# Edge groups of seven tiles in place of eight in a graph-network layer, with 64-column one-hots and an earlier sum of x and h

## The chip, the cores and the metric

One core of a Trainium2 chip runs the program. The metric is the device time of one execution in microseconds, as the median of several runs. TensorE is called PE below, VectorE DVE, ScalarE ACT, GpSimd POOL, and SyncE SP; the last one only issues transfers here.

## What is computed

6250 nodes have 96 features each; 106250 edges are sorted by their destination.

```python
h = jnp.maximum(_layernorm(x, axis=-1), 0.0)
msg = jax.nn.relu(h[src] + edge_attr)
aggr = jax.ops.segment_sum(msg, dst, num_segments=6250)
t = h + aggr
t = jax.nn.relu(t @ W1 + b1) @ W2 + b2
out = x + (h + jax.nn.relu(t))
```

## The kernel before

**Groups.** The edges are cut into groups of `EG` = 8 tiles of 128 edges. There are `NF` = 103 full groups and a last one of `RT` = 6 tiles, `NG` = 104 in all, and a tail of 10 edges. Four sets of buffers (`NS` = 4) are taken in turn: group g = 4i + s has set s and belongs to round i.

**Rows of h.** Each tile needs h at its 128 sources. `PG` = 7 tiles of a group are gathered by POOL with one indirect DMA each (L449) from a table of h in HBM. The eighth tile is fetched by PE from group `FG` = 4 on, in `fetch_rows` (L1110): h lies in SBUF as a bf16 table in three parts, and 49 matmuls with a one-hot `choose` as weights sum its rows into `row_ps`. DVE makes `choose` in two halves (L832, `choose_rows`) from the sources that SP loads as `src_all`; the half may be written once `fetched` says that the fetch before has read it. DVE adds the three parts up (L843).

**Messages.** DVE adds the rows to the edge features in pairs of tiles (`ADD` = 2, L863), ACT takes the relu (L552) and makes the one-hot `pick` of destinations relative to the group's first node, `WIN` = 80 columns wide (L543, L547). PE multiplies message and one-hot for each tile in `window` (L1077), and DVE adds the 96x80 result at the group's place in `sums` (`add_window`, L880). If a group's nodes spanned `WIN` or more, code at the end would do all of it again in another way.

**Order on the engines.** It is written out by hand. On PE group g's turn is `fetch_rows(g + 1)`, then `window(g)`. On DVE it is `choose_rows(g + 1)`, the sum of the fetched parts of g, the adds of g, and `add_window(g - 1)`. On SP it is the load of indices (after `summed`, that is, after the buffer's last adds), of `src_all`, and of edge features (after `multiplied`, the last window of that set).

**Blocks of the two layers.** 24 blocks of 256 nodes (`NJ`) and a tail of 106 nodes go through the two layers. From round `LAG` = 3 on, each round also does one block: PE's first layer (L1132) ahead of window s = 2, ACT's relu (L616), PE's second layer (L1139) between the last fetch of the round and `window(3)`, and DVE's `finish_block` (L907) at the end of the round. `EARLY` = `ROUNDS` - `LAG` = 22 blocks are done so, and two after the last group. A block may only be done early when the windows behind it have all been added; code at the end would repeat the layers if this had not been so.

**x + h.** `finish_block` needs x + h in node order. DVE adds h to `xk` in seven pieces of `XB` = 7 columns of 96 (L921), one after each of the groups 5 to 11. Then SP stores `xk` to HBM (L385), waits for it, and loads it again in the other layout (L387, L388). In SP's program this lies ahead of the loads of group 15 (`load_group(LAG * NS + NS - 1, ...)`). DVE waits for `xh_in` ahead of the rounds with blocks.

Of the kernel before, what the change touches and what calls it, by code (L numbers as in the profile page):

```python
# [23 lines left out]
ALU = mybir.AluOpType  # L24
# [4 lines left out]
def gnn_kernel(nc, x, src, dst, edge_attr, W1, b1, W2, b2, out):  # L29
    N, D = x.shape  # L30
    E = src.shape[0]
    P = 128
    EPS = 1e-5

    EG = 8
    GE = EG * P
    PG = EG - 1
    GPE = PG * P
# [4 lines left out]
    TE = E - E1  # L43
    NG = NF + 1
    assert 0 < TE <= P and NG <= P and PG <= 2 * RT < 2 * PG
    WIN = 80
    NS = 4
    FIRST = 0
    ROUNDS = (NG - 1) // NS
# [2 lines left out]
    FR = 2  # L52
    FG = 4
# [9 lines left out]
    NT = N - NM  # L63
    NB = -(-N // WIN)


    FB = 2
    ADD = 2
    CB = 5
    XB = 7  # L70
    LAG = 3
    EARLY = ROUNDS - LAG
    AJ = 8
    assert LAG * NS - (NS + 1) == -(-(-(-N // P)) // XB)
    assert NM + P == P * (-(-N // P))
    assert 0 < NT <= P and NJ % 4 == 0 and NJ - 2 <= EARLY < NJ

    TK = -(-N // P)
# [25 lines left out]
    with ExitStack() as ctx:  # L104
        def sb(name, shape, dt=F32):
            return ctx.enter_context(nc.sbuf_tensor(name, shape, dt))
# [4 lines left out]
        def sem(name):  # L111
            return ctx.enter_context(nc.semaphore(name))
# [11 lines left out]
        xk = sb("xk", [P, TK * D])  # L124
        hk = sb("hk", [P, TK * D])
# [10 lines left out]
        eps = sb("eps", [P, 1])  # L136
        sums = sb("sums", [D, N + WIN])
        w1 = sb("w1", [D, D])
# [13 lines left out]
        span = sb("span", [NG, 1])  # L152
        relT = sb("relT", [P, NG, EG])
        less_rel = sb("less_rel", [P, NG, EG])
        tail_src = sb("tail_src", [TE, 1], I32)
# [14 lines left out]
        bases = sb("bases", [1, NG + 1], I32)  # L170
        node_id = sb("node_id", [P, WIN])
        block_id = sb("block_id", [P, WIN])

# [7 lines left out]

        idx = [sb(f"idx{s}", [P, EG], I32) for s in range(NS)]
        hsrc = [sb(f"hsrc{s}", [P, EG * D]) for s in range(NS)]
        msg = [sb(f"msg{s}", [P, EG * D]) for s in range(NS)]

        t_hsrc = sb("t_hsrc", [TE, D])
        t_msg = sb("t_msg", [TE, D])
        t_pick = sb("t_pick", [TE, WIN])
        e_stats = [sb(f"e_stats{s}", [P, EG, 6]) for s in range(NS)]
# [4 lines left out]
        e_shift = [sb(f"e_shift{s}", [P, EG]) for s in range(NS)]  # L194
        pick = [sb(f"pick{s}", [P, EG, WIN]) for s in range(NS)]

# [31 lines left out]
        xh_done = sem("xh_done")  # L228
# [35 lines left out]
        chosen = [sem(f"chosen{b}") for b in range(2)]  # L264
# [41 lines left out]
        def landed(s, rnd):  # L306

            if isinstance(rnd, int) and rnd < late[s]:
                return 16 * EG * (rnd + 1)
            return 16 * late[s] + 16 * PG * (rnd + 1)  # L310
# [5 lines left out]
        def _(sp):  # L316
            def load_idx(g, s, rnd):
                if rnd is not FIRST:
                    sp.wait_ge(summed[s], rnd)
                sp.dma_start(idx[s][:, 0:PG], src_main[:, bass.ds(g, 1), :]).then_inc(idx_in[s], 16)  # L320
                if isinstance(g, int) and g < FG:
                    sp.dma_start(idx[s][:, PG:EG], src_last[:, g, :]).then_inc(idx_last[s], 16)

            def load_src_all(g, s):

                sp.dma_start(src_all[s][:, :], src_groups[bass.ds(g, 1), GPE:GE].broadcast_to([P, P])
                             ).then_inc(src_all_in[s], 16)

            def load_attr(g, s, rnd):
                if rnd is not FIRST:  # L330
                    sp.wait_ge(multiplied[s], rnd)
                sp.dma_start(msg[s][:, 0:PG * D], e_main[:, bass.ds(g, 1), :]).then_inc(attr_in[s], 16)
                sp.dma_start(msg[s][:, PG * D:EG * D], e_last[:, bass.ds(g, 1), :]).then_inc(attr_in[s], 16)
# [9 lines left out]
            def load_group(g, s, rnd):  # L343
                load_idx(g, s, rnd)
                if not isinstance(g, int) or g >= FG:
                    load_src_all(g, s)
                load_attr(g, s, rnd)
# [30 lines left out]
                load_src_all(NS + s, s)  # L378
            for s in range(NS):
                load_attr(NS + s, s, 1)  # L380
            for g in range(FR * NS, LAG * NS + NS - 1):
                load_group(g, g % NS, g // NS)

            sp.wait_ge(xh_done, 1)
            sp.dma_start(xh_table, xk[:, :]).then_inc(xh_stored, 16)  # L385
            sp.wait_ge(xh_stored, 16)
            sp.dma_start(xm, xh_main).then_inc(xh_in, 16)  # L387
            sp.dma_start(xt[0:NT, :], xh_rows[NM:N, :]).then_inc(xh_in, 16)  # L388
            load_group(LAG * NS + NS - 1, NS - 1, LAG)

            with sp.Fori(LAG + 1, ROUNDS) as i:
                for s in range(NS):
                    load_group(i * NS + s, s, i)
                store_block(i - (LAG + 1), i - LAG)
            for s in range(PEELED - 1):
# [10 lines left out]
            with sp.If(is_outside == 1):  # L406
                sp.wait_ge(out_ready, NJ + 1)
                with sp.Fori(1, NF + 1) as nth:
                    g = bass.ds(nth - 1, 1)
# [253 lines left out]
        def _(dve):  # L663
# [43 lines left out]
            for b, (k0, k1) in enumerate(batches):  # L707
# [3 lines left out]
                for k in range(k0, k1):  # L711
                    last = nc.vector.bn_stats(stats[:, k, :], xk[:, k * D:(k + 1) * D])
# [22 lines left out]
            def sum_rows(s):  # L735

                dve.wait_ge(e_std_done[s], 1)
                row_scale(e_mean[s][:, :], e_rstd[s][:, :], e_shift[s][:, :], e_scale_done[s])
                rows = hsrc[s][:, :].rearrange("p (j d) -> p j d", d=D)
                dve.wait_ge(e_scale_done[s], 1)  # L740
                if s:
                    dve.wait_ge(e_scaled[s - 1], 1)
                scale_rows(rows, rows, e_rstd[s][:, :], e_shift[s][:, :], e_rstd_ps, e_shift_ps, e_scaled[s])
                dve.wait_ge(attr_in[s], 32)
                dve.wait_ge(e_scaled[s], 1)
                for j in range(0, EG, ADD):
                    part = slice(j * D, (j + ADD) * D)
                    last = nc.vector.scalar_tensor_tensor(msg[s][:, part], hsrc[s][:, part], 0.0, msg[s][:, part],
                                                          ALU.max, ALU.add)
                last.then_inc(summed[s], 1)  # L750
# [85 lines left out]
            def group(g, s, rnd, last=False):  # L836

                fetches = not last and (not isinstance(g, int) or g >= FG)
                if not last and (not isinstance(g, int) or FG <= g + 1 < NF):
                    choose_rows(g + 1, (s + 1) % NS, rnd + (s + 1) // NS)  # L840
                if fetches:
                    dve.wait_ge(fetched[1], g - (FG - 1))
                    nc.vector.tensor_reduce(hsrc[s][:, PG * D:EG * D],  # L843
                                            row_ps[s % 2][:, 0:PARTS * D].rearrange("p (c d) -> p d c", c=PARTS),
                                            AX.X, ALU.add).then_inc(rows_summed, 1)
                    dve.wait_ge(rows_summed, g - (FG - 1))
                dve.wait_ge(attr_in[s], 32 * (rnd + 1))
                if last:
                    for n, (j0, j1) in enumerate(last_steps):
                        if n:  # L850
                            add_window(g - 1, s - 1, rnd)
                            dve.wait_ge(last_gathered, 16 * (RT - j0))
                        else:
                            dve.wait_ge(gathered[s], landed(s, rnd - 1) + 16 * j1)
                        part = slice(j0 * D, j1 * D)
                        nc.vector.tensor_tensor(msg[s][:, part], msg[s][:, part], hsrc[s][:, part], ALU.add
                                                ).then_inc(summed[s], 1)
                    return
                else:
                    dve.wait_ge(gathered[s], landed(s, rnd))  # L860
                    for j in range(0, EG, ADD):
                        part = slice(j * D, (j + ADD) * D)
                        added_up = nc.vector.tensor_tensor(msg[s][:, part], msg[s][:, part], hsrc[s][:, part],  # L863
                                                           ALU.add)
                    added_up.then_inc(summed[s], 1)
                if rnd is not FIRST:
                    add_window(g - 1, (s - 1) % NS, rnd if s > 0 else rnd - 1)
# [45 lines left out]
                nc.vector.scalar_tensor_tensor(out_t[0:NT, :], y_ps[NJ % 2][0:NT, 0:D], 0.0, xt[0:NT, :],  # L913
                                               ALU.max, ALU.add).then_inc(out_ready, 1)

            group(NS, 0, 1)
            for g in range(NS + 1, LAG * NS):
                group(g, g % NS, g // NS)
                n = g - (NS + 1)
                part = slice(n * XB * D, min((n + 1) * XB, TK) * D)  # L920
                last = nc.vector.tensor_tensor(xk[:, part], xk[:, part], hk[:, part], ALU.add)  # L921
            last.then_inc(xh_done, 1)
            dve.wait_ge(chosen[1], LAG * NS - FG)

            dve.wait_ge(xh_in, 32)
            dve.wait_ge(h_stored, 32)
# [326 lines left out]
```

## Time and profile before

| | us |
|---|---|
| median of 3 runs | 955.88 (955.67 to 957.05) |
| the profiled execution, its own time | 954.89 |
| its span | 953.1 |
| mean granted clock of PE | 0.95 |

| engine | busy us | share |
|---|---|---|
| PE | 823.5 | 86% |
| POOL | 701.4 | 74% |
| DVE | 631.4 | 66% |
| ACT | 420.3 | 44% |

The own time is the span and 1.8 us around it. The busy shares are means over stages that are limited in different ways: a start of some 80 us, two rounds without blocks, a pause at 142 to 161 us, rounds with blocks up to 449 us in which the chain that ended last runs over PE, and rounds after it in which it runs over POOL. "Issue" on POOL is the time between one gather's end and the next one's start.

### The profile page before, as it was taken

The numbers are of one execution on the slowest core, as the hardware profiler recorded it, in microseconds if no ns is written. First come the engines' busy times: TensorE is split into PE (matmuls) and PEld (weight loads), VectorE is DVE, ScalarE is ACT, GpSimd is POOL, SyncE is SP. The second block draws the span as 40 slices with busy tenths as digits, with TensorE's granted clock in tenths as the row PEclk, the third lists the DMA queues.
The fourth block names the chain that finished last, engine by engine and source line by source line (L and its number), as shares of the span: only waits on it lengthen the run. The fifth ranks groups of instructions, "written<-read, shape, count | busy, mean of one in ns | idle before, by whom it ended". The sixth has DMA issues, their size and how long they took to land.

```text
span 953.1 us, 20265 instructions
## 1 busy us (share of the span) xinstructions
PE 823.5 (86%) x6751; PEld 663.9 (70%) x6751; DVE 631.4 (66%) x1228; ACT 420.3 (44%) x1113; POOL 701.4 (74%) x742
## 2 busy tenths in 40 slices
PE   0478992999999999999999999998998998999984
PEld 0256871877777787787778778776776776777773
DVE  6986862676676676667767666666666666666751
ACT  4874441534443444453444443344344334434432
POOL 6676774777777777777777777777777777777773
PEclk9988995999999999999999999999999999999995
DMA  8424455443444443444444434443443344344321
GB/s 218 142 46 124 97 176 166 101 95 89 97 102 99 101 91 90 101 99 98 97 105 96 94 97 95 101 101 80 100 102 84 96 102 98 83 100 101 86 68 32
DMA packets 91512, 96.44 MB, mean 101 GB/s; under 512 B 46796, under 2 KB 65870, under 8 KB 90853
## 3 DMA queue, kind: packets, MB, share of 16 engines
q1 hardware_dynamic: 67470, 58.61, 21.8%
q0 software_dynamic: 23424, 35.98, 19.4%
q10 hardware_dynamic: 598, 1.60, 0.7%
q8 instruction: 10, 0.16, 0.1%
q14 instruction: 10, 0.08, 0.0%
HBM read 88.90 MB, written 7.22 MB: 101 GB/s over the span
## 4 chain that ended last, share of the span: by engine, by line
POOL 37%; PE 28%; issue 16%; DVE 3%; DMA 0%; POOLq 0%; DVEq 0%; ACT 0%; SPq 0%
POOL hsrc L449 37%; PE row_ps L1110 23%; PE win_ps L1077 4%; DVE choose L832 2%; PE tr_ps L1132 1%; PE y_ps L1139 0%; DVE src_off L824 0%; DMA hsrc<-h_rows,idx 0%; DMA idx<-src 0%; DVE const_ps L827 0%; POOLq L104 0%; POOLq L477 0%; DVEq L927 0%; PE row_ps L1139 0%; DVE xk L921 0%
## 5 line engine op out<-in xcount | busy, mean ns | idle before, releaser
L449 POOL DMA_INDIRECT hsrc<-h_rows,idx x707 | 675.8, 956 | 229.3 <-issue 209.1
L1110 PE MATMUL row_ps<-table,choose 128*128 128x288 bf16 x4851 | 634.7, 293 | 55.5 <-DVE choose L832 55.2
L1110 PEld LDWEIGHTS row_ps<-table,choose 128*128 128x128 bf16 x4851 | 480.7, 100 | 189.6 <-DVE choose L832 57.8
L832 DVE TENSOR_TENSOR choose<-col_ids,const_ps 128x3200 bf16<-128x3200 bf16 x198 | 349.2, 1786 | 70.7 <-PE row_ps L1110 65.9
L552 ACT ACTIVATE msg<-msg 128x768 f32<-128x768 f32 x103 | 86.8, 843 | 485.7 <-DVE msg L863 485.7
L543 ACT ACTIVATE pick<-node_id,less_rel 128x80 f32<-128x80 f32 x830 | 218.9, 346 | 0.0
L863 DVE TENSOR_TENSOR msg<-msg,hsrc 128x192 f32<-128x192 f32 x400 | 117.4, 354 | 131.1 <-DMA hsrc<-h_rows,idx 127.0
L1077 PE MATMUL win_ps<-pick,msg 128*96 128x80 f32 x1660 | 160.5, 250 | 27.5 <-ACT msg L552 24.7
L1077 PEld LDWEIGHTS win_ps<-pick,msg 128*96 128x96 f32 x1660 | 153.6, 167 | 39.8 <-issue 34.5
L547 ACT ACTIVATE pick<-pick 128x640 f32<-128x640 f32 x104 | 76.5, 736 | 3.3
L907 DVE SCALAR_TENSOR_TENSOR hk<-y_ps,xk 128x192 f32 (+1 forms) x23 | 8.2, 358 | 62.6 <-PE y_ps L1139 62.6
L843 DVE TENSOR_REDUCE hsrc<-row_ps 128x96 f32<-128x288 f32 x99 | 44.6, 451 | 0.0
L824 DVE TENSOR_SCALAR src_off<-src_all,row 128x128 bf16<-128x128 int32 x99 | 27.6, 279 | 24.2 <-issue 21.4
L1032 PE MATMUL row_ps<-hk,ident 128*128 128x480 f32 (+1 forms) x14 | 9.3, 752 | 39.4 <-ACT table L568 34.4
L1032 PEld LDWEIGHTS row_ps<-hk,ident 128*128 128x128 f32 x14 | 3.0, 245 | 41.3 <-issue 36.3
L460 POOL DMA_INDIRECT hsrc<-x,idx x24 | 23.2, 968 | 9.0 <-issue 7.0
L880 DVE TENSOR_TENSOR sums<-sums,win_ps 96x80 f32 x104 | 23.6, 227 | 8.7 <-PE win_ps L1077 7.8
L827 DVE COPY const_ps<-src_off 128x64 int32<-128x64 int32 x99 | 22.6, 228 | 3.4
L1132 PE MATMUL tr_ps<-sums,w 96*96 (+1 forms) x48 | 16.2, 423 | 2.5 <-DVE sums L880 2.5
L616 ACT ACTIVATE act<-tr_ps,b1c 96x256 f32<-96x256 f32 (+1 forms) x25 | 11.4, 458 | 14.0 <-PE tr_ps L1132 12.3
L1139 PE MATMUL y_ps<-w2b,act 97*128 97x96 f32 x92 | 13.9, 274 | 0.0
L1139 PEld LDWEIGHTS y_ps<-w2b,act 97*128 97x128 f32 x92 | 12.8, 197 | 1.0 <-ACT act L616 0.5
(123 smaller groups left out, 149.1 us busy)
## 6 DMA issues: line engine op xcount, KB each, us to landing
msg<-edge_attr SPq DMA_DIRECT2D x103, 336.0 KB
hsrc<-h_rows,idx POOLq DMA_INDIRECT x707, 2.4
src_all<-src SPq DMA_DIRECT2D x99, 64.0 KB, 3.0
msg<-edge_attr SPq DMA_DIRECT2D x103, 48.0 KB
xh_rows<-xk SPq DMA_DIRECT2D x1, 2352.0 KB, 9.6
xk<-xh_rows SPq DMA_DIRECT2D x1, 2304.0 KB
out<-hk SPq DMA_DIRECT2D x24, 96.0 KB
idx<-src SPq DMA_DIRECT2D x103, 3.5 KB
```

The lines of the kernel that those rows point to most:

```text
L449: nc.gpsimd.indirect_dma_start(out=hsrc_s[:, j * D:(j + 1) * D], out_offset=None, in_=h_rows, in_offset=bass.IndirectOffsetOnAxis(ap=idx_s ...
L543: last = nc.scalar.activation(pick[s][:, j, :], node_id[:, :], ACT.Abs, bias=less_rel[:, bass.ds(g, 1), j])
L547: nc.scalar.activation(pick[s][:, 0:tiles, :], pick[s][:, 0:tiles, :], ACT.Relu, bias=1.0, scale=-1.0).then_inc(picked[s], 1)
L552: nc.scalar.activation(msg[s][:, :], msg[s][:, :], ACT.Relu).then_inc(relu_done[s], 1)
L824: nc.vector.tensor_scalar(src_off[:, :], src_all[s][:, :], row0[:, 0:1], None, ALU.subtract).then_inc(src_off_ready, 1)
L832: nc.vector.tensor_tensor(choose[:, k0:k1, :], col_ids[:, k0:k1, :], src_ps.unsqueeze(1).broadcast_to([P, k1 - k0, P]), ALU.is_equal).then ...
L843: nc.vector.tensor_reduce(hsrc[s][:, PG * D:EG * D], row_ps[s % 2][:, 0:PARTS * D].rearrange("p (c d) -> p d c", c=PARTS), AX.X, ALU.add). ...
L863: added_up = nc.vector.tensor_tensor(msg[s][:, part], msg[s][:, part], hsrc[s][:, part], ALU.add)
L1077: last = nc.tensor.matmul(win_ps[s % 2][0:D, 0:WIN], msg[s][:, j * D:(j + 1) * D], pick[s][:, j, :], start=(j == 0), stop=(j == tiles - 1))
L1110: last = nc.tensor.matmul(row_ps[s % 2][:, 0:PARTS * D], choose[:, k, :], table[:, k, :, :].rearrange("p c d -> p (c d)"), start=(k == 0), ...
L1132: nc.tensor.matmul(tr_ps[k][0:D, 0:BN], w1[:, :], blocks[:, bass.ds(j, 1), :, :].rearrange("f j t p -> f (j t) p"), start=True, stop=True) ...
L1139: last = nc.tensor.matmul(y_ps[k][:, t * D:(t + 1) * D], act1[k][:, t * P:(t + 1) * P], w2b[:, :], start=True, stop=True)
```

## The change

`EG` becomes 7: six tiles of a group are gathered and one is fetched. That makes `NF` = 118 full groups, `RT` = 4, `NG` = 119 and `ROUNDS` = 29. `WIN` becomes 64; the widest group of these inputs spans 57 nodes, so the code for wider ones isn't entered. `LAG` becomes 6, so that 23 blocks are done in the rounds 6 to 28 and one at the end. The sum of x and h is made in five pieces of ten columns after the groups 4 to 8, and SP stores it after the loads of group 12 and loads it again after those of group 15. The last pair of DVE's adds has one tile.

```diff
-    EG = 8
+    EG = 7
...
-    WIN = 80
+    WIN = 64
...
-    XB = 7
-    LAG = 3
+    XB = 10
+    XG = 5
+    XR = FR + 1
+    LAG = 6
...
-            for g in range(FR * NS, LAG * NS + NS - 1):
+            for g in range(FR * NS, XR * NS + 1):
                 load_group(g, g % NS, g // NS)
-
             sp.wait_ge(xh_done, 1)
             sp.dma_start(xh_table, xk[:, :]).then_inc(xh_stored, 16)
+            for g in range(XR * NS + 1, XR * NS + NS):
+                load_group(g, g % NS, g // NS)
             sp.wait_ge(xh_stored, 16)
             sp.dma_start(xm, xh_main).then_inc(xh_in, 16)
             sp.dma_start(xt[0:NT, :], xh_rows[NM:N, :]).then_inc(xh_in, 16)
-            load_group(LAG * NS + NS - 1, NS - 1, LAG)
+            if LAG > XR:
+                with sp.Fori(XR + 1, LAG + 1) as i:
+                    for s in range(NS):
+                        load_group(i * NS + s, s, i)
...
                     for j in range(0, EG, ADD):
-                        part = slice(j * D, (j + ADD) * D)
+                        part = slice(j * D, min(j + ADD, EG) * D)
...
-            group(NS, 0, 1)
-            for g in range(NS + 1, LAG * NS):
+            for g in range(NS, XR * NS):
                 group(g, g % NS, g // NS)
-                n = g - (NS + 1)
-                part = slice(n * XB * D, min((n + 1) * XB, TK) * D)
-                last = nc.vector.tensor_tensor(xk[:, part], xk[:, part], hk[:, part], ALU.add)
-            last.then_inc(xh_done, 1)
-            dve.wait_ge(chosen[1], LAG * NS - FG)
+                n = g - NS
+                if n < XG:
+                    part = slice(n * XB * D, min((n + 1) * XB, TK) * D)
+                    summed_xh = nc.vector.tensor_tensor(xk[:, part], xk[:, part], hk[:, part], ALU.add)
+                    if n == XG - 1:
+                        summed_xh.then_inc(xh_done, 1)
+            dve.wait_ge(chosen[1], XR * NS - FG)
+            if LAG > XR:
+                with dve.Fori(XR, LAG) as i:
+                    for s in range(NS):
+                        group(i * NS + s, s, i)
 
             dve.wait_ge(xh_in, 32)
```

**SP, around the store and the load of x + h.** `idx` are the indices of the gathers, `src_all` the sources of the fetched tile, `msg` the edge features. Before, from the loads of group 14 to those of group 15:

```order
L320 DMA idx<-src 128x7
L326 DMA src_all<-src 128x128
L332 DMA msg<-edge_attr 128x672
L333 DMA msg<-edge_attr 128x96
L385 DMA xh_rows<-xk 128x4704
L387 DMA xk<-xh_rows 128x24x192
L388 DMA xt<-xh_rows 106x96
L320 DMA idx<-src 128x7
L326 DMA src_all<-src 128x128
```

With the change, from the end of group 12's loads over those of group 13:

```order
L335 DMA msg<-edge_attr 128x96
L386 DMA xh_rows<-xk 128x4704
L322 DMA idx<-src 128x6
L328 DMA src_all<-src 128x128
L334 DMA msg<-edge_attr 128x576
L335 DMA msg<-edge_attr 128x96
```

Behind the same four rows for group 14, which are left out, come those of group 15 and the load back:

```order
L322 DMA idx<-src 128x6
L328 DMA src_all<-src 128x128
L334 DMA msg<-edge_attr 128x576
L335 DMA msg<-edge_attr 128x96
L390 DMA xk<-xh_rows 128x24x192
L391 DMA xt<-xh_rows 106x96
L393 UNCONDITIONAL_BRANCH
```

The store has moved ahead of the loads of three groups, and these lie between it and the load back. The branch is the start of the loop with the loads of group 16 and later.

**PE, one round with a block** (`row_ps` is the fetch, `win_ps` the window, `tr_ps` and `y_ps` the two layers). Before:

```order
L1110 MATMUL row_ps<-table,choose 128x288 x49
L1132 ISA
L1132 MATMUL tr_ps<-sums,w 96x256
L1077 MATMUL win_ps<-pick,msg 96x80 x8
L1108 REGISTER_ALU
L1110 MATMUL row_ps<-table,choose 128x288 x49
L1137 REGISTER_ALU
L1139 MATMUL y_ps<-w2b,act_0 128x96 x2
L1077 MATMUL win_ps<-pick,msg 96x80 x8
```

With the change:

```order
L1121 MATMUL row_ps<-table,choose 128x288 x49
L1143 ISA
L1143 MATMUL tr_ps<-sums,w 96x256
L1088 MATMUL win_ps<-pick,msg 96x64 x7
L1119 REGISTER_ALU
L1121 MATMUL row_ps<-table,choose 128x288 x49
L1148 REGISTER_ALU
L1150 MATMUL y_ps<-w2b,act_0 128x96 x2
L1088 MATMUL win_ps<-pick,msg 96x64 x7
```

The order is the same; each window has seven matmuls with 64 columns, and each fetch has its 49 matmuls as before.

## Rows read from the trace of the kernel before

**Rows 1.** The page: busy time by engine, and the last chain by engine.

```profile
PE 823.5 (86%) x6751; PEld 663.9 (70%) x6751; DVE 631.4 (66%) x1228; ACT 420.3 (44%) x1113; POOL 701.4 (74%) x742
...
POOL 37%; PE 28%; issue 16%; DVE 3%; DMA 0%; POOLq 0%; DVEq 0%; ACT 0%; SPq 0%
```

**Rows 2.** The chain of waits over one round (start us, us, what).

```profile
398.80 7.85 PE row_ps L1110 x49
406.65 1.34 PE win_ps L1077 x16
...
421.34 0.46 PE tr_ps L1132 x2
...
423.14 6.00 PE row_ps L1110 x49
429.15 0.43 PE y_ps L1139 x4
...
432.79 1.42 PE row_ps L1110 x9
```

**Rows 3.** Groups of instructions by line: POOL's gathers (busy, mean ns, idle before).

```profile
L449 POOL DMA_INDIRECT hsrc<-h_rows,idx x707 | 675.8, 956 | 229.3 <-issue 209.1 <-DMA idx<-src 17.9 <-DMA h_rows<-hk 2.4
```

**Rows 4.** The timeline at the end of that round: DVE's way to the next fetch.

```profile
429.75 0.36 DVE L907 SCALAR_TENSOR_TENSOR hk<-y_ps,xk 128x192 f32 x1 [4.90 <-PE y_ps L1139]
...
430.92 3.48 DVE L832 TENSOR_TENSOR choose<-col_ids,const_ps 128x3200 bf16<-128x3200 bf16 x2
432.79 3.58 PE L1110 MATMUL row_ps<-table,choose 128*128 128x288 bf16 x18 [1.88 <-DVE choose L832]
```

**Rows 5.** Stretches of that idle time and after it, then single rounds (PEclk third from the end).

```profile
430.90:432.80 1.90, 0.02 (x2) 0.01 (x1) 1.88 (x2) 0.00 (x0) 1.29 (x3) 1.00 0.52 99
434.80:436.80 2.00, 2.00 (x10) 1.30 (x9) 1.77 (x7) 0.54 (x1) 1.47 (x2) 0.50 0.19 40
...
397.00:431.00 34.00, 32.11 (x266) 26.21 (x266) 23.15 (x42) 14.85 (x41) 25.75 (x27) 0.95 0.42 96
...
501.20:536.30 35.10, 33.22 (x291) 27.66 (x289) 25.68 (x49) 16.34 (x45) 26.54 (x29) 1.00 0.39 94
```

**Rows 6.** The timeline at the store and the load back of x + h.

```profile
137.40 0.33 SPq L385 DMA_DIRECT2D xh_rows<-xk  x1
...
147.44 4.32 SPq L388 DMA_DIRECT2D xt<-xh_rows  x1
...
158.38 0.28 DVE L824 TENSOR_SCALAR src_off<-src_all,row 128x128 bf16<-128x128 int32 x1 [21.02 <-issue]
...
160.95 7.71 PE L1110 MATMUL row_ps<-table,choose 128*128 128x288 bf16 x49 [19.16 <-DVE choose L832]
```

**Rows 7.** The page's DMA issues (KB each, us to landing): the store of x + h.

```profile
xh_rows<-xk SPq DMA_DIRECT2D x1, 2352.0 KB, 9.6
```

**Rows 8.** The timeline of the start: DVE's first group, and PE's fetch of group 6.

```profile
30.57 1.37 DVE L730 BATCH_NORM_STATS2 e_stats<-hsrc 128x6 f32<-128x96 f32 x8
...
33.64 1.22 DVE L756 TENSOR_REDUCE base<-dstf 104x1 f32<-104x1024 f32 x1
...
90.20 6.17 PE L1110 MATMUL row_ps<-table,choose 128*128 128x288 bf16 x49
```

**Rows 9.** The timeline: matmuls with 96-column weights, 128 and 80 moving columns.

```profile
39.20 0.60 PE L1043 MATMUL win_ps<-ident,hk 128*96 128x128 f32 x4
39.64 0.60 PE L1043 MATMUL y_ps<-ident,hk 128*96 128x128 f32 x4
...
413.83 1.51 PE L1077 MATMUL win_ps<-pick,msg 128*96 128x80 f32 x16
```

**Rows 10.** The timeline at the end: DVE's last addition of a window, and the last store's issue.

```profile
944.63 0.23 DVE L880 TENSOR_TENSOR sums<-sums,win_ps 96x80 f32 x1 [1.91 <-PE win_ps L1077]
...
950.45 0.30 SPq L355 DMA_DIRECT2D out<-out_t  x1
```

**Rows 11.** Groups by line: ACT's relu of a group of eight tiles.

```profile
L552 ACT ACTIVATE msg<-msg 128x768 f32<-128x768 f32 x103 | 86.8, 843 | 485.7 <-DVE msg L863 485.7
```

More of the change, by code:

```diff
@@ L69, in gnn_kernel @@
     CB = 5
-    XB = 7
-    LAG = 3
+    XB = 10
+    XG = 5
+    XR = FR + 1
+    LAG = 6
     EARLY = ROUNDS - LAG
     AJ = 8
-    assert LAG * NS - (NS + 1) == -(-(-(-N // P)) // XB)
+    assert XG == -(-(-(-N // P)) // XB) and XG <= NS + 1 and LAG >= XR
     assert NM + P == P * (-(-N // P))
@@ L861, in group @@
                     for j in range(0, EG, ADD):
-                        part = slice(j * D, (j + ADD) * D)
+                        part = slice(j * D, min(j + ADD, EG) * D)
                         added_up = nc.vector.tensor_tensor(msg[s][:, part], msg[s][:, part], hsrc[s][:, part],
```

## The prediction

> **What bounds the kernel now.** I read the page first, then the chain of waits, then the timeline at the places where the chain changes engine. PE has most busy time, POOL is next, yet the chain lies on POOL for 37% and on PE for 28% [rows 1]: the bound changes within the run, so I take it stage by stage.
>
> From 161 us to about 449 us the chain is a repeating round on PE [rows 2]: a fetch in 7.85 us, three in 6.00, windows of 1.345 (16 matmuls each, as every product of f32 is two), 0.46 for the first layer, and then 3.64 us from the end of the last fetch (429.15) to the start of the next (432.79). Sum: 7.85 + 3 x 6.00 + 3 x 1.345 + 0.46 + 3.64 = 33.98 us, which is the distance of 398.80 and 432.79. The 3.64 us are not PE's work: `finish_block` waits for the second layer, and only behind it does DVE work on the sources and `choose` [rows 4]. The second layer and `window(3)` lie beside that way, and PE then idles 1.88 us. After that idle time the granted clock goes from 1.00 (2.4 GHz) to 0.50 (1.2 GHz) [rows 5], which is what makes the first fetch 1.85 us longer.
>
> POOL needs 956 ns for a gather and, by 209.1 us of issue over 707 gathers, 296 between two [rows 3]: 1.252 us each, 28 x 1.252 = 35.1 us a round. That is above 33.98, so POOL's lead runs out and from 449 us the rounds last 35.1 us. The two engines are close, and this change shifts work from POOL to PE.
>
> Between the two lies a pause. SP stores x + h at 137.40, loads it back with 4.32 us in which its queue is blocked at 147.44, and the sources of the next group come behind that; DVE had waited 21.02 us, PE 19.16 [rows 6].
>
> **The change, part by part.** I build the new path from PE's starts, in the trace's own span.
>
> *Number of fetches.* There are 118 - 4 = 114 fetches in place of 103 - 4 = 99, each with the same 49 matmuls. 15 x 6.00 = 90 us more of PE's work. Gathers fall from 732 to 717: 15 x 1.252 = 18.8 us less for POOL. This is the main term.
>
> *Windows.* The number of tiles stays 830, so seven in a window in place of eight. 16 matmuls take 1.345, 84 ns each. With the same 96-column weights, four with 128 moving columns start 0.44 us after the four before them, 110 ns each [rows 9]. Were time proportional to the moving columns, 80 would take 69 ns, and they take 84: a part doesn't shrink with columns. So a window is 14 x 84 = 1.18 us at the most, and 14 x 67 = 0.94 if 64 columns are proportional to 80. I take 1.18, as the comparison with 128 shows a floor near 84.
>
> The Trainium skill (TensorE: Matmul & The Clock Gate, section "LDWEIGHTS (loading the stationary operand)") has a weight load last P / 1.2 ns for P weight columns, whatever moves past. By its figure 96 columns give an estimate of 80 ns, the floor that the 84 ns hint at; by it the narrower one-hot gains nothing on PE, which speaks against that part of the change.
>
> *A round with a block.* The 3.64 us stay, as none of DVE's steps there changes its shape; the shorter window beside them only makes PE idle 0.17 longer. Without a fall of the clock a round is 4 x 6.00 + 3 x 1.18 + 0.46 + 3.64 = 31.64; with one it is 33.49. POOL needs 24 x 1.252 = 30.1, so PE is the bound in every round. How often does the clock fall? In the seven rounds from 193 to 431 us it did each time (0.95 over the round), in the thirteen from 431 to 887 us five times [rows 5] (the last of the seven and one of the thirteen, at 1.00, stand there): 12 of 20. A new period puts the idle time elsewhere from round to round, as in the second stretch. I take six in ten, 32.75 us a round. Bounds: 31.64 and 33.49.
>
> *Rounds without a block.* PE's turn is 6.00 + 1.18 = 7.18; POOL's is 6 x 1.252 = 7.52, but POOL is three groups ahead there. Over 19 groups it loses 19 x 0.34 = 6.5 us of that lead, which holds until the rounds with blocks give it back.
>
> *The sum of x and h.* Pieces of 960 in place of 672 elements a partition; they lie behind `add_window`, where DVE has spare time beside a 6.00 us fetch. No cost. If DVE were late, the next `choose` and so the fetch would be. The pause of rows 6 goes: the store lies ahead of three groups' loads and the load back ahead of group 16's, some 3 turns before anything needs them. What may be late next is group 13's indices behind the store (9.6 us to its landing [rows 7]) and group 16's behind the load back (4.32 us and its landing). POOL's lead should hide them: 0, bounds 0 and +10.
>
> *Start.* DVE's work on the three groups of x shrinks by one eighth. Statistics of 1.37, two scalings of about 1 and the adds of some 1.2 make 4.4 us, so 0.55 a group and 1.7 in all; the passes over 1024 destinations, of which the longest are 1.22, lose some 0.4 [rows 8]. With 2.0 us less, the fetch of group 6, at 90.20 before [rows 8], starts at 88.2.
>
> *End.* From the end of the fetch of group 117: its sum 0.45, adds 1.0, relu 0.74 (seven eighths of 0.84 [rows 11]), window 1.2, then the last group's adds, relu, window and addition 2.6, together 6.0. Before, 8.5 us lay between the last addition (944.63) and the span's end (953.1) [rows 10], with two blocks and the tail; one block less takes off 1.2. So 13.3.
>
> **Sum.** 88.2 + 19 x 7.18 (groups 6 to 24) = 224.6. The first round with a block has no idle time ahead of it: 31.6, 256.2. 22 more at 32.75: 976.7. The fetch of group 117: 6.00 + 0.6 x 1.85 = 7.1, 983.8. End 13.3: 997.1. The own time is 1.8 above the span and the median of the runs 1.0 above that own time: 999.9, so I say 999.5, 4.6% slower than 955.88. As a check by differences: +90 of fetches, -19 of the pause, -15 of what POOL made PE wait for in 13.5 rounds (1.1 each), and small terms.
>
> **The rivals.**
>
> *POOL stays the bound and the kernel is faster.* The second half of the chain is all POOL's, and PE's pure work in a new round is 4 x 6.00 + 4 x 1.18 + 0.89 = 29.6, under POOL's 30.1. If DVE's way through `finish_block` no longer opened a gap, and the clock stayed up, the rounds would last 30.1: 224.6 + 23 x 30.1 + 6 + 13.3 = 936, 939 as a median, 1.8% faster. It decides when the 3.64 us shrink by 1.6 or more. Against it: nothing of the change touches that way. Chance 0.03.
>
> *Windows go by their columns.* At 0.94 a window the path loses 0.24 x (19 + 69) = 21 us: 979. If the clock also never fell, 22.6 x 1.11 = 25 us less: 954, no change to slightly faster. For it: no row has 64 columns. Against it: the 84 against 110 ns. Chances 0.09 and 0.02.
>
> *The clock.* It never or rarely falls: 974. It falls in nearly every round: 1016. Chances 0.10 and 0.10.
>
> *The pause moves.* The store and the load back delay indices by more than POOL's lead, and PE waits up to 10 us in the rounds 3 to 5: 1010. For it: SP's queue was blocked by these transfers before. Against it: the distance. Chance 0.07.
>
> *The change doesn't do what it says.* A group wider than 64, or a block ahead of its windows, would start the repeated work and cost hundreds of us. The destinations of these inputs span 57 at most, and each early block's nodes lie at least 74 before its windows. No chance worth a number.
>
> **How the numbers follow.** The forecast has 0.59, with its own range of 988 to 1011. 972 to 1016 takes in the clock's bounds, the moved pause and the narrow windows, and leaves out some 0.1. A measurement of this kernel tells 0.2% from no change. Faster: 0.04 (POOL, and half of the last window case). Within 0.2%: 0.01. Slower: 0.95.
>
> **What would show it.** In the new profile the chain should lie on PE for most of the span and hardly on POOL; POOL should wait for indices in most rounds. The pause of 19 us is gone. A round with a block lasts 31.6 or 33.5 us, with 3.64 between fetches at its end. A window's 14 matmuls take 1.18 us. The forecast is wrong if PE's fetches begin less than 31.6 us apart by round, if the chain runs over POOL, or if PE waits for `choose` elsewhere than at the end of a round.

## The result, and the profile after

| | before | after |
|---|---|---|
| median, us | 956.46 (4 runs, 955.67 to 959.10) | 1002.8 (4 runs, 1000.82 to 1004.41) |
| ratio | 1 | 1.0482 (95% interval 1.0463 to 1.0501) |
| span of the profiled execution, us | 953.1 | 1002.1 |

The change makes the kernel 4.8% slower. 999.5 us was forecast, with a range of 972 to 1016.

The page of the changed kernel, its busy times and the chain that ended last by engine, answers to [rows 1]:

```profile
PE 901.8 (90%) x7485; PEld 735.0 (73%) x7485; DVE 709.9 (71%) x1373; ACT 405.5 (40%) x1143; POOL 690.4 (69%) x727
...
PE 86%; DVE 9%; ACT 2%; issue 1%; DMA 1%; DVEq 1%; SPq 0%
```

POOL had 37% of the chain and has left it; PE has 86%, and DVE's 9% contain its step at the end of each round. PE's busy time rose by 78 us. The 15 fetches more are 90 us of it; against them stands a mean granted clock of 0.964 in place of 0.948, by these two numbers and the spans an estimate of some 14 us less. What POOL waited for ahead of its gathers, to be held against [rows 3]:

```profile
POOL hsrc L455 <- issue: 200.6, 653, 0.7
POOL hsrc L455 <- DMA idx<-src: 67.2, 41, 9.5
```

The numbers are us in total, times, and the longest. 67.2 us go to indices, where [rows 3] had 17.9: POOL is ahead and stands before buffers that PE and DVE have not given back.

The chain of waits over one round with a block (start us, us, what), as [rows 2]:

```profile
389.33 7.85 PE row_ps L1121 x49
397.18 1.16 PE win_ps L1088 x14
398.34 6.00 PE row_ps L1121 x49
404.34 1.16 PE win_ps L1088 x14
405.50 6.00 PE row_ps L1121 x49
411.50 0.45 PE tr_ps L1143 x2
411.95 1.16 PE win_ps L1088 x14
413.12 6.00 PE row_ps L1121 x49
419.12 0.43 PE y_ps L1150 x4
...
420.78 1.83 DVE choose L838
...
422.66 6.18 PE row_ps L1121 x49
```

A fetch costs 6.00 as before, a window 1.16. From the end of the fourth fetch (419.12) to the next one's start (422.66) lie 3.54 us. The round, from one first fetch to the next, takes 33.33. The next fetch begins at full clock and takes 6.18. The stretches between such first fetches, the first three and the last of 22 (length; busy us of PE, PEld, DVE, ACT, POOL; clock third from the end), as in [rows 5]:

```profile
258.86:290.77 31.91, 29.71 (x259) 24.71 (x259) 23.02 (x42) 12.51 (x37) 24.29 (x26) 1.00 0.41 97
290.77:324.10 33.33, 31.38 (x259) 25.49 (x259) 22.82 (x42) 12.52 (x37) 25.10 (x28) 0.95 0.40 89
324.10:357.67 33.57, 31.38 (x259) 25.46 (x259) 22.99 (x42) 12.51 (x37) 25.64 (x27) 0.95 0.41 95
...
948.63:981.84 33.21, 31.38 (x258) 25.49 (x259) 22.64 (x42) 12.52 (x37) 17.22 (x19) 0.95 0.28 70
```

Eight of the 22 rounds stay at 1.00 and take 31.66 to 31.91; fourteen show 0.95 and take 33.21 to 33.57. The mean is 722.98 / 22 = 32.86.

The timeline where x + h is stored and loaded back, as [rows 6]:

```profile
120.77 0.43 SPq L386 DMA_DIRECT2D xh_rows<-xk  x1
122.02 0.33 SPq L322 DMA_DIRECT2D idx<-src  x1
...
131.86 0.95 POOL L455 DMA_INDIRECT hsrc<-h_rows,idx  x1 [3.50 <-DMA idx<-src]
...
142.74 4.48 SPq L391 DMA_DIRECT2D xt<-xh_rows  x1
```

SP's queue is blocked for 4.48 us, much as before, and POOL waits 3.50 us for the indices that were issued behind the store: 9.8 us lie between their issue and the gather, where it was 2.4 one group earlier (114.85 to 117.24). PE goes on through all of it: from 91.24 to 227.34 its chain has 19 fetches and windows in 136.1 us, 7.16 each. The pause of 19 us is gone.

### The profile page after: what moved, and what is told of

Its sections match the earlier page's. It is cut to its first block, busy times and chain, and to the rows that moved or that the text cites. A ratio compares the mean times of both kernels' runs of the same rounds, so it can differ in the third digit from the quotient of the medians.

```text
span 1002.1 us, 22399 instructions
## 1 busy us (share of the span) xinstructions
PE 901.8 (90%) x7485; PEld 735.0 (73%) x7485; DVE 709.9 (71%) x1373; ACT 405.5 (40%) x1143; POOL 690.4 (69%) x727
## 4 chain that ended last, share of the span: by engine, by line
PE 86%; DVE 9%; ACT 2%; issue 1%; DMA 1%; DVEq 1%; SPq 0%
PE row_ps L1121 71%; PE win_ps L1088 11%; DVE choose L838 4%; PE tr_ps L1143 1%; DVE src_off L830 1%; PE y_ps L1150 1%; DMA xk<-x 1%; DVE stats L718 1%; DVE const_ps L833 1%; PE row_ps L1043 1%; DVE table L786 0%; ACT sums L587 0%; ACT hk L542 0%; ACT hk L538 0%; DVEq L938 0%
## 5 line engine op out<-in xcount | busy, mean ns | idle before, releaser
L1121 PE MATMUL row_ps<-table,choose 128*128 128x288 bf16 x5586 | 730.3, 293 | 50.9 <-DVE choose L838 50.9
L1121 PEld LDWEIGHTS row_ps<-table,choose 128*128 128x128 bf16 x5586 | 555.8, 101 | 201.2 <-DVE choose L838 52.2
L838 DVE TENSOR_TENSOR choose<-col_ids,const_ps 128x3200 bf16<-128x3200 bf16 x228 | 405.4, 1787 | 130.4 <-PE row_ps L1121 123.1
L558 ACT ACTIVATE msg<-msg 128x672 f32<-128x672 f32 x118 | 90.0, 763 | 525.9 <-DVE msg L869 525.9
L549 ACT ACTIVATE pick<-node_id,less_rel 128x64 f32<-128x64 f32 x830 | 209.3, 333 | 0.0
L1088 PE MATMUL win_ps<-pick,msg 128*96 128x64 f32 x1660 | 158.5, 247 | 4.2 <-ACT msg L558 3.3
L913 DVE SCALAR_TENSOR_TENSOR hk<-y_ps,xk 128x192 f32 x23 | 8.2, 358 | 110.9 <-PE y_ps L1150 110.9
L553 ACT ACTIVATE pick<-pick 128x448 f32<-128x448 f32 (+1 forms) x119 | 68.5, 575 | 3.8
L830 DVE TENSOR_SCALAR src_off<-src_all,row 128x128 bf16<-128x128 int32 x114 | 37.0, 325 | 1.6 <-issue 0.7
L886 DVE TENSOR_TENSOR sums<-sums,win_ps 96x64 f32 x119 | 25.3, 212 | 12.0 <-PE win_ps L1088 10.7
```

The source lines that it names most:

```text
L549: last = nc.scalar.activation(pick[s][:, j, :], node_id[:, :], ACT.Abs, bias=less_rel[:, bass.ds(g, 1), j])
L553: nc.scalar.activation(pick[s][:, 0:tiles, :], pick[s][:, 0:tiles, :], ACT.Relu, bias=1.0, scale=-1.0).then_inc(picked[s], 1)
L558: nc.scalar.activation(msg[s][:, :], msg[s][:, :], ACT.Relu).then_inc(relu_done[s], 1)
L830: nc.vector.tensor_scalar(src_off[:, :], src_all[s][:, :], row0[:, 0:1], None, ALU.subtract).then_inc(src_off_ready, 1)
L838: nc.vector.tensor_tensor(choose[:, k0:k1, :], col_ids[:, k0:k1, :], src_ps.unsqueeze(1).broadcast_to([P, k1 - k0, P]), ALU.is_equal).then ...
L1088: last = nc.tensor.matmul(win_ps[s % 2][0:D, 0:WIN], msg[s][:, j * D:(j + 1) * D], pick[s][:, j, :], start=(j == 0), stop=(j == tiles - 1))
```

## The experiments

The times are medians of several runs, each ratio against the kernel before on the same chip (955.69 us for the first four, 957.83 for the other four).

**1. The block's last step a group later.** If the 3.64 us between two fetches [rows 2, 4] are DVE's way through `finish_block`, it is enough to do that step behind the first group of the next round.

```diff
-            with dve.Fori(LAG, ROUNDS) as i:
-                for s in range(NS):
-                    group(i * NS + s, s, i)
-                finish_block(i - LAG, 0, i - (LAG - 1))
+            for s in range(NS):
+                group(LAG * NS + s, s, LAG)
+            with dve.Fori(LAG + 1, ROUNDS) as i:
+                group(i * NS, 0, i)
+                finish_block(i - (LAG + 1), 0, i - LAG)
+                for s in range(1, NS):
+                    group(i * NS + s, s, i)
             for s in range(PEELED):
                 group(ROUNDS * NS + s, s, ROUNDS, last=s == PEELED - 1)
+                if s == 0:
+                    finish_block(EARLY - 1, 0, EARLY)
```

> The changed kernel, with the block's last step on VectorE put behind the first group of the next round, so that choose for the next fetch no longer waits for the second layer. My theory (TensorE bounds every round, and 3.64 us of a round are VectorE's way through that step): TensorE's round falls to 4 x 7.16 + 0.46 + 0.43 = 29.5 us, below the 30.1 us of GpSimd's 24 gathers, so the rounds become bound by gathers at 30.1 and the time falls by 22 x (32.86 - 30.05) = 62 us or a little more, to 936 to 944 us. Rival (the 3.64 us are something else, such as the loop's own overhead): 995 or more.

Measured: 943.49 us (941.13 to 944.24), ratio 0.9875 (0.9851 to 0.9899). This is 59 us below the changed kernel and 1.2% below the kernel before. The page's last chain by engine, and then two stretches (columns as above):

```profile
POOL 48%; PE 25%; issue 18%; DVE 4%; ACT 2%; DMA 1%; POOLq 1%; SPq 0%; DVEq 0%
```

```profile
300.00:601.00 301.00, 300.06 (x2610) 249.64 (x2608) 227.98 (x415) 124.71 (x370) 227.85 (x241) 1.00 0.42 98
601.00:901.00 300.00, 296.86 (x2565) 245.69 (x2564) 225.21 (x409) 124.19 (x370) 227.45 (x239) 1.00 0.41 97
```

PE is busy 99.3% of these 601 us, the clock stays at 1.00, and POOL does 480 gathers, one in 1.252 us. In the whole run PE waits 5.8 us for `choose` where it was 50.9. Both engines are full at once, and the chain goes over to the gathers. DVE's loop is still there with 22 turns, so it wasn't the loop's own overhead.

**2. The same edit in the kernel before.** The diff is the same, on the old file.

> The kernel before, with the same edit. My theory: its second half is bound by 28 gathers a round, and its first half only used up the lead that the pause had given GpSimd, so the edit is worth next to nothing: 950 to 956 us. Rival (the wait in the round costs wherever it stands): 22 rounds of 2 to 4 us less, 880 to 910 us.

Measured: 954.17 us (10 runs, 952.29 to 955.29), ratio 0.9976 (0.9960 to 0.9993). An edit that is worth 59 us with seven tiles is worth 1.5 to 2.3 us with eight. The wait of 4.90 us in [rows 4] is there with seven tiles too (4.77 us ahead of `finish_block` in the round above). What differs is what bounds the kernel: POOL has 55% of the last chain in this run and PE 6%.

**3. Only the early sum of x and h.** Eight tiles, 80 columns, blocks from round 3 on, and the load back ahead of group 14's loads.

```diff
-    EG = 7
+    EG = 8
...
-    WIN = 64
+    WIN = 80
...
-    LAG = 6
+    LAG = 3
...
             for g in range(XR * NS + 1, XR * NS + NS):
                 load_group(g, g % NS, g // NS)
-            sp.wait_ge(xh_stored, 16)
-            sp.dma_start(xm, xh_main).then_inc(xh_in, 16)
-            sp.dma_start(xt[0:NT, :], xh_rows[NM:N, :]).then_inc(xh_in, 16)
+                if g == XR * NS + 1:
+                    sp.wait_ge(xh_stored, 16)
+                    sp.dma_start(xm, xh_main).then_inc(xh_in, 16)
+                    sp.dma_start(xt[0:NT, :], xh_rows[NM:N, :]).then_inc(xh_in, 16)
```

> The changed kernel with groups of eight tiles, 80 columns and blocks from round 3 on, so that of the change only the early sum of x and h is left (with the load back ahead of the loads of group 14). My theory: the pause of 19 us goes from TensorE's path, but GpSimd idled only 9.3 us in it and bounds the rest, so 944 to 949 us. Rival (the pause counts in full): 935 us. If the load back is itself waited for, up to 955.

Measured: 948.42 us (945.83 to 950.17), ratio 0.9915 (0.9885 to 0.9944). PE's wait at this place, in the timeline:

```profile
149.50 7.77 PE L1122 MATMUL row_ps<-table,choose 128*128 128x288 bf16 x49 [4.33 <-DVE choose L839]
```

4.33 us in place of 19.16 [rows 6]: 15 us of the pause are gone, and 7.3 us of them reach the end. In the old pause POOL had idled for 9.27 us:

```profile
159.06 0.95 POOL L449 DMA_INDIRECT hsrc<-h_rows,idx  x1 [9.27 <-DMA idx<-src]
```

Its waits for indices fall from 17.9 us [rows 3] to 10.2 in all, which is about what the kernel gains. So this half of the change is a gain of 0.9% by itself.

**4. 80 columns again.**

```diff
-    WIN = 64
+    WIN = 80
```

> The changed kernel with one-hot columns for 80 nodes in place of 64. My theory (the weights of 96 columns set the time of these matmuls, 84 ns each): the same time within 3 us, 1000 to 1005, and a window's 14 matmuls in 1.18 us on the chain in place of 1.16. Rival (64 columns made them faster): 14 x 17 ns in each of 88 windows on the path, 21 us more.

Measured: 1001.1 us (1000.06 to 1001.64), ratio 1.0471 (1.0445 to 1.0497), against 1002.8 and 1.0482: no difference beyond the intervals. The chain of waits:

```profile
396.39 1.17 PE win_ps L1088 x14
397.56 6.00 PE row_ps L1121 x49
```

A window takes 1.17 us with 80 columns, 84 ns a matmul, and 1.16 with 64, 83 ns. The Trainium skill (TensorE: Matmul & The Clock Gate, section "LDWEIGHTS (loading the stationary operand)") sets a load of P weight columns at P / 1.2 ns, which makes an estimate of 80 ns for 96 columns; by that rule the trace agrees. The second layer's matmuls in the chain above bear it out: they have 128 weight columns and 96 moving ones, and four take 0.43 us, 107 ns each. By moving columns alone they would take 83, going by the 110 ns for 128 moving columns [rows 9]. What the 64 columns do save is on ACT: its busy time is 427.6 us with 80 and 405.5 with 64, which is beside the path.

**5. The idle time filled.** 14 matmuls at the end of each round; nobody reads their result.

```diff
                     window(s, i)
+                for k in range(14):
+                    nc.tensor.matmul(tr_ps[1][:, 0:PARTS * D], ident_less[:, :],
+                                     table[:, k, :, :].rearrange("p c d -> p (c d)"), start=True, stop=True)
```

> The changed kernel with 14 matmuls more (1.7 us at the full clock) at the end of each round with a block, whose result nobody reads; they lie in the 2.0 to 2.2 us in which TensorE idles before the next fetch. My theory (the idle time is what makes the clock fall, in some 13 of 22 rounds, at 1.6 us each): the granted clock stays up in the rounds, and the time falls by 18 to 22 us, to 980 to 985. Rival (the clock falls for another reason, or the gap is longer than the fill): no change, or up to 5 us more where the filling runs at the low clock and delays the fetch.

Measured: 977.38 us (975.75 to 980.46), ratio 1.0221 (1.0189 to 1.0253), 25 us below the changed kernel, which is more than the 18 to 22 that I expected. PE's timeline at the end of a round, and the stretch of that round:

```profile
411.74 1.88 PE L1184 MATMUL tr_ps<-table,ident_less 128*128 128x288 bf16 x14
413.86 6.18 PE L1121 MATMUL row_ps<-table,choose 128*128 128x288 bf16 x49 [0.24 <-DVE choose L838]
```

```profile
413.86:445.55 31.69, 31.42 (x273) 25.91 (x273) 22.80 (x42) 12.52 (x37) 23.80 (x26) 1.00 0.42 93
```

The next fetch still waits for `choose`, but at a granted clock of 1.00. The 21 rounds from 255.31 to 922.38 all begin with a fetch of 6.17 or 6.18 us, and take 31.77 on the mean in place of 32.86: 22 x 1.09 = 24 us. Work without any use makes the kernel faster by what the low clock cost.

**6 and 7. Shorter fetches.** 45, then 37 of the 49 matmuls; the rows of h in the last columns of the table are left out, so the output is not that of the layer. The diff is that for 45; for 37 it has 12 in place of 4.

```diff
-                    for k in range(k0, k1):
+                    for k in range(k0, min(k1, TK - 4)):
...
-                                                start=(k == 0), stop=(k == TK - 1))
+                                                start=(k == 0), stop=(k == TK - 4 - 1))
```

> The changed kernel with 45 of the 49 matmuls of each fetch; the last four columns of the table are left out, so the rows of those nodes are missing from the fetched tiles. My theory (TensorE bounds all rounds, so each fetch counts in full): 114 x 4 x 0.1225 = 56 us less, 945 to 950. The round is then 32.86 - 1.96 = 30.9 us, just above the gathers' 30.1. Rival (gathers bound part of the run): clearly less, 960 or more.

> The same with 37 of the 49 matmuls. Were TensorE still the bound, 114 x 12 x 0.1225 = 168 us less, 835. My theory: the round of 24 gathers, 30.1 us, becomes the floor, so it stops at 932 to 942, within 15 us of the run with 45 matmuls.

Measured: 946.95 us (944.44 to 947.55) with 45, 56 less than the changed kernel, which is 114 x 4 x 0.1225 to the microsecond; and 935.84 (935.18 to 937.02) with 37, only 11 less again where PE's work falls by another 112. The chain of the second by engine:

```profile
POOL 61%; issue 24%; DVE 7%; PE 3%; ACT 2%; DMA 1%; POOLq 1%; SPq 0%; DVEq 0%
```

So the two bounds are measured: down to 45 matmuls the fetches count in full (PE still has 75% of that run's last chain, POOL 6%), and the gathers of this grouping set a floor near 936 us. The prediction's rival with POOL as the bound had 939.

**8. Eight tiles with both edits.** Experiment 3 with experiment 1's diff.

> Groups of eight tiles with the early sum of x and h and with the block's last step put behind the next round's first group. My theory: bound by 732 gathers throughout, 35.06 us a round of 32 tiles (1.096 a tile) where groups of seven take 30.05 for 28 (1.073): about 944, no better than eight tiles with the early sum alone by more than 4 us, and above the changed kernel with the late last step. Rival (the waits in the round count): 930 or less.

Measured: 945.54 us (944.69 to 947.21), ratio 0.9875 (0.9852 to 0.9899). It is bound by gathers (POOL has 58% of the last chain, PE 10%). By the medians the late last step takes 3 us off what experiment 3 had, but the intervals of the two ratios overlap. Against the kernel before of their own runs, it and experiment 1 (943.49) are equal, both at 0.9875. The saving of gathers by seven tiles was forecast to show between them and doesn't beyond the intervals; part of the reason may be POOL's waits for indices, 17.3 us in experiment 1 against 8.7 here. What else there is was not separated.

## Why the prediction was right, and where it was off

The terms against the profiled execution, in us of the span:

| term | forecast | measured |
|---|---|---|
| start of the fetch of group 6 | 88.2 | 91.24 (91.07 in the timeline) |
| 19 turns without a block | 136.4 | 136.1 |
| first round with a block | 31.6 | 31.5 (227.34 to 258.86) |
| 22 rounds | 720.5 | 722.98 |
| fetch of group 117 and the end | 20.4 | 20.3 (981.84 to 1002.1) |
| span | 997.1 | 1002.1 |

The span is 5.0 us above the forecast, the median only 3.3. That is luck: the forecast put the median 1.0 us above the profiled execution's own time, and it lies 1.2 below it (1003.96).

- **The fetches bound the kernel:** shown. 56 us for four matmuls less in each of 114 fetches (experiment 6), at the forecast's own 0.1225 us each.
- **The 3.64 us:** 3.54 to 3.78 in the trace and 3.41 ahead of the last fetch, and shown to be DVE's way through `finish_block` (experiment 1). What varies is the step on the sources, 0.29 us in some rounds and 0.52 in others.
- **How often the clock falls:** 14 of 22 rounds, six in ten were taken. That the idle time makes it fall was a reading of two rows in the prediction; experiment 5 shows it. The size of a fall is 33.44 - 31.86 = 1.58 us by the two kinds of rounds, where 1.85 was used; a round without a fall was sized 0.2 too short. Part of both is one reading: 1.85 is 7.85 - 6.00, but a first fetch behind idle time takes 6.18 at the full clock too. The two errors nearly cancel.
- **The windows:** a narrower one-hot gains nothing (experiment 4).
- **The pause:** gone, and what it moved to is 3.50 us of POOL's lead. But the prediction's check by differences priced it at PE's full 19 us, and that holds only because PE is the bound afterwards. With eight tiles its removal brings 7 us (experiment 3). That check is also looser than it sounds: its three terms give 1012 us, and the "small terms" hold 12 us, above all the falls of the clock, which 33.98 has in every round and the forecast in six of ten (0.4 x 22 x 1.85 = 16 us).
- **The start** is the step that failed. 2.0 us less than 90.20 was forecast, because DVE has an eighth less to do, and the profiled execution has 0.9 more (91.07 in the same view). In the timeline of the changed kernel:

```profile
41.31 1.16 DVE L771 TENSOR_SCALAR less_rel<-tr_ps 128x357 f32<-128x357 f32 x2 [1.08 <-PE tr_ps L1069]
...
66.21 2.47 PE L1088 MATMUL win_ps<-pick,msg 128*96 128x64 f32 x14 [1.55 <-ACT msg L558]
68.48 8.24 PE L1121 MATMUL row_ps<-table,choose 128*128 128x288 bf16 x49
```

And the same window and fetch before:

```profile
66.75 1.56 PE L1077 MATMUL win_ps<-pick,msg 128*96 128x80 f32 x16 [1.94 <-ACT msg L552]
68.14 6.17 PE L1110 MATMUL row_ps<-table,choose 128*128 128x288 bf16 x49
```

DVE's work did shrink (the statistics take 1.21 in place of 1.37), but in the first group DVE then waits 1.08 us for PE's transposes before L771, and PE's window of group 1, which the fetch of group 4 stands behind, begins only 0.5 us earlier (66.21 against 66.75). The shorter windows give another 0.8. The larger part is the clock, which the forecast left out here. The granted clock over that window, the fetch of group 4 and the fetch of group 5 was 1.00, 1.00 and 0.69 before, and 0.50, 0.74 and 0.78 now: 1.1 and 2.1 us more, then 1.0 less. So what failed is the base of the sum: 90.20 comes from an execution whose start happened to be a fast one. The other three executions with eight tiles have that fetch at 92.96, 93.23 and 93.58 us (experiments 2, 8 and 3), the other three with seven tiles and whole fetches at 87.52, 89.76 and 90.06 (5, 1 and 4). The means of four are 92.5 and 89.6. The saving itself is there in these executions, though they scatter by 3.4 us with eight tiles and by 3.6 with seven; that DVE's shorter work is its cause is not shown.

The rival that PE's pure work of 29.6 us a round fits under POOL's 30.1 was judged rightly for this change and turned out to be the way to a faster kernel: nothing in the change closes the gap, and experiment 1 closes it.

## What to carry to other kernels

Before work moves from one engine to another, compare both by round, not by share of busy time: here one needed 33.98 us and the other 35.1, and a move of an eighth turned the order round and cost more on the one side (90 us) than it freed on the other (19). Look for the wait on the engine that takes the work first: a step that can be done one group later was worth 2 us while the gathers were the bound and 59 us once they were not. A removed pause is worth about what the engine that bounds the rest idled in it: 7.3 us gained here for 9.3 of idling with eight tiles. And a row of one execution is a thin base where executions of one kernel differ by 3 us at that place.

## What the runs showed of the hardware that was not expected

Idle times of 2.0 to 2.2 us at the same place of every round were followed by the low clock (1.2 GHz) in 14 rounds and not in 8, mostly two with and one without; with 14 matmuls of 0.12 us without use in that gap it stayed at 2.4 GHz, and the time was 25 us, 2.5%, less. Indices issued 1.3 us behind the store of 2.4 MB on the same queue were used by POOL 9.8 us after their issue, in place of 2.4, and POOL waited 3.50 us of that.
